# First attention: where the splits of kept weight tiles, the fetches of P tiles and one context load stand in the order of work

**Profiler page.** One profiled execution on the slowest core, in us unless ns is written; L12 is line 12 of the kernel. 1 busy time (PEld: TensorE's weight loads), 2 busy tenths in 40 slices (PEclk: granted clock), 3 DMA queues, 4 the chain that ended last, 5 costly groups with the idle time before them and its releaser, 6 DMA issues.

```text
span 3887.6 us, 63400 instructions
## 1 busy us (share of the span) xinstructions
PE 3737.7 (96%) x20588; PEld 2779.1 (71%) x20588; DVE 2703.7 (70%) x5753; ACT 2233.5 (57%) x4852; POOL 1950.1 (50%) x1981
## 2 busy tenths in 40 slices
PE   9999999999999998999999998999999989999999
PEld 6776676677777766776676766667666768888887
DVE  6666665567776767888888887888888863444334
ACT  6555555555555556878878777777777752111111
POOL 5544444434544545777777656667676642112101
PEclk9999999999999999999999999999999999999999
DMA  6666667454555566666666547666666683122210
GB/s 200 201 188 195 200 195 201 132 151 131 141 136 136 133 187 171 171 170 167 170 171 167 148 145 189 174 167 160 168 162 168 176 223 95 60 67 71 67 29 33
DMA packets 867943, 584.64 MB, mean 150 GB/s; under 512 B 641824, under 2 KB 690976, under 8 KB 866592
## 3 DMA queue, kind: packets, MB, share of 16 engines
q1 hardware_dynamic: 853648, 538.63, 51.7%
q10 hardware_dynamic: 13968, 41.95, 3.4%
HBM read 189.29 MB, written 237.50 MB: 110 GB/s over the span
## 4 chain that ended last, share of the span: by engine, by line
PE 40%; ACT 6%; POOL 6%; issue 5%; DVE 5%; DMA 1%; SPq 0%; DVEq 0%; POOLq 0%; ACTq 0%
PE psV L1599 6%; POOL QS L2436 5%; PE psT L1568 4%; PE psS L1547 4%; PE psS L1492 3%; PE psS L1494 3%; PE psS L1493 3%; PE psJ L1492 3%; ACT PR L1879 2%; PE psJ L1494 2%; PE psJ L1493 2%; PE psT L1492 2%; PE psT L1494 2%; PE psT L1493 2%; ACT plain L1898 1%
## 5 line engine op out<-in xcount | busy, mean ns | idle before, releaser
L2436 POOL TENSOR_SCALAR QS<-QK 32x1024 fp32r<-32x1024 f32 (+2 forms) x1152 | 1237.2, 1074 | 865.1 <-DVE QK L2098 435.3
L1879 ACT ACTIVATE PR<-PR,MN 128x512 f32<-128x512 f32 x1536 | 1100.9, 718 | 587.6 <-DVE MN L2080 484.0
L2080 DVE CUSTOM_DVE_ANT_0 PR<-psS,RAW 128x512 f32<-128x512 f32 x1024 | 694.0, 682 | 411.4 <-PE psS L1544 321.5
L1568 PE MATMUL psT<-ID,PR 128*128 128x128 f32 x3912 | 598.0, 276 | 63.5 <-ACT PR L1879 58.3
L1568 PEld LDWEIGHTS psT<-ID,PR 128*128 128x128 f32 x3912 | 472.3, 141 | 198.1 <-ACT PR L1879 103.8
L1599 PE MATMUL psV<-plain 128*32 128x512 f32 (+1 forms) x3072 | 508.9, 611 | 15.0 <-DMA plain<-split_rows 8.1
L1547 PE MATMUL psS<-QS 128*128 128x512 f32 x1024 | 453.4, 444 | 25.2 <-DVE PR L2084 11.1
L2084 DVE TENSOR_SCALAR_CACHE_REDUCE PR<-psS 128x512 f32<-128x512 f32 x512 | 345.3, 683 | 104.3 <-PE psS L1547 102.3
L1918 ACT ACTIVATE PR<-psS,COLS 128x512 f32<-128x512 f32 x128 | 88.3, 690 | 565.4 <-PE psS L1494 565.4
L2176 DVE COPY plain<-psT 128x512 f32<-128x512 f32 x530 | 361.6, 682 | 0.0
L1898 ACT ACTIVATE plain<-psT 128x512 f32<-128x512 f32 x448 | 263.0, 587 | 87.9 <-PE psT L1568 86.4
(11 more groups left out here) (162 smaller groups left out, 8429.0 us busy)
## 6 DMA issues: line engine op xcount, KB each, us to landing
split_rows<-plain SPq DMA_DIRECT2D x366, 256.0 KB, 2.7
split_rows<-RAW SPq DMA_DIRECT2D x192, 256.0 KB, 2.5
x<-Y SPq DMA_DIRECT2D x96, 256.0 KB, 2.4
RAW<-x SPq DMA_DIRECT2D x96, 256.0 KB, 3.5
Y<-x SPq DMA_DIRECT2D x96, 256.0 KB, 3.3
kept_c<-R SPq DMA_DIRECT2D x32, 512.0 KB, 4.1
kept<-ROWS SPq DMA_DIRECT2D x32, 512.0 KB, 3.5
R<-kept_c ACTq DMA_DIRECT2D x8, 2048.0 KB, 8.6
```

Of the source, the lines that this page charges most:

```text
L1568: mm = nc.tensor.transpose(dst[:, kt * P:(kt + 1) * P], prob(st, k)[:, kt * P:(kt + 1) * P], ID[:, :])
L1879: nc.scalar.activation(prob(st, k), prob(st, k), ACT.Exp, bias=MN[:, k % 8:k % 8 + 1], scale=-1.0, accum_out=row_sums(st, SM, g)[:, qt, j: ...
L2080: nc.vector.tensor_tensor_reduce(out=prob(st, k), in0=psS[:, n % 2], in1=FB[:, k % NT], scale=-st.scale, scalar=BIG, op0=ALU.add, op1=ALU. ...
L2436: nc.gpsimd.tensor_scalar(to, pair, 1.0, 1.0, ALU.mult, ALU.mult).then_inc(stacked, 1)
```

**Timings so far.**

| | us |
|---|---|
| median of 3 runs (lowest, highest) | 3891.62 (3890.29, 3897.64) |
| the profiled execution | 3889.44 |
| its span in the trace | 3887.6 |
| TensorE busy | 3737.7 (96%) |
| VectorE busy | 2703.7 (70%) |
| ScalarE busy | 2233.5 (57%) |
| GpSimd busy | 1950.1 (50%) |

**Reference program.**

```python
qh, kh, vh = (t @ w for t, w in ((q, w_q), (k, w_k), (v, w_v)))       # 16 heads of 64
attn = einsum('bhqd,bhkd->bhqk', qh * scale, kh) + add_attn
attn = softmax(where(mask == 0, NEG_INF, attn))
out = einsum('bhqk,bhkd->bhqd', attn, vh)
out = layernorm(out @ w_o + residual)                                  # then two attentions more, then
h = relu(x @ ff_w1.T + ff_b1); x = layernorm(x + h @ ff_w2.T + ff_b2)  # the feed-forward layer
```

**Change tried.** Four numbers in the tables of places move. In L0a, the split of a kept tile into its high half stands 3.5 slots behind the load, where it stood 1.5; the low half 4.5, where it was 3; the store 5, where it was 3.5. In L0a and L0b, the fetch of a P tile stands 4.25 slots behind its score, where it stood 3.5, with its store at 2.5 as before. The load of the fourth context tile for the next batch stands at -10, where it stood at -8.8. No instruction is added or removed.

```diff
-KEEP_AHEAD = {0: (0, 25, 6.75, (0,), (("KEEP_LOAD", 0), ("KEEP_HI", 1.5), ("KEEP_LO", 3), ("KEEP", 3.5))),
+KEEP_AHEAD = {0: (0, 25, 6.75, (0,), (("KEEP_LOAD", 0), ("KEEP_HI", 3.5), ("KEEP_LO", 4.5), ("KEEP", 5))),
...
 WIDE = {
     "TILE": (1, 2, 3, 4),
-    "SENT": (1, 1.5, 2.5, 3.5),
+    "SENT": (1, 1.5, 2.5, 4.25),
...
-    "LOAD_C": (-19.5, -19, -11.2, -8.8),
+    "LOAD_C": (-19.5, -19, -11.2, -10),
```

**Estimate beforehand.** The prediction took TensorE to bound both wide attentions. It summed 5 us for late exponentials and stacked pieces and 1.5 us for loads issued sooner to 6.5 us, giving 3885 us, range 3876 to 3893.

**Effect.** New time over old: 0.998, so close to no change.

| | before | after |
|---|---|---|
| median of 21 runs, us | 3890.72 | 3882.42 |
| lowest, highest | 3885.51, 3897.64 | 3877.15, 3891.79 |
| ratio, 95% interval | | 0.998 [0.9974, 0.9985] |
| profiled execution's span, us | 3887.6 | 3879.5 |

The change makes the kernel 0.2% faster, 8.3 us by the medians. The two profiled spans differ by 8.1 us, so the two traces can be laid side by side. TensorE runs the same products in the same order in both, so one product's start tells how far ahead the kernel after is. These are rows of the timeline of TensorE, before first, for a score product at the start of the second batch of L0b and for a projection product six batches later (start, duration, what it waited for).

A forecast was written before the change was run, and what follows sets the result against it.

The forecast's parts named there:

- the waits that the prediction counted at 5 us: TensorE's waits for late exponentials and stacked pieces, 6.5 us together, scaled down to 5 us since some have other causes.
- ScalarE's waits should almost all go: ScalarE's in-order waits for the kept tile's load, 36.5 us in 16 waits, almost all vanish with the split at 3.5 slots.
- and with them most of GpSimd's: GpSimd's waits behind ScalarE, 43.3 us in 17 waits, mostly vanish together with ScalarE's waits for the kept tile's load.
- that term, counted at nearly its whole size: TensorE's 3.1 us wait for the stacked pieces, counted as caused by stuck splits, within the 6.5 us scaled to 5.
- The term for late exponentials: TensorE's 3.4 us wait for the exponential, counted as caused by stuck splits, within the 6.5 us scaled to 5.
- 0.75 slot more should take most of the queue's 282.2 us: Sync queue between a store of P and its fetch: 2.1 us more room removes most of 142 waits of 2.0 us.
- The 1.5 us counted for loads issued sooner: Sync queue: once freer, it issues loads sooner, counted as 1.5 us of gain.
- The cost of late fetches: Later fetches and the earlier fourth context load delay products in both stages, losing 18 us: 3903 us; given little, slower 0.11.

**Why the prediction was right in time, and where its steps were off.**

The forecast was 3885 us, 6.6 us below before, range 3876 to 3893; measured were 3882.42 us, 8.3 us below. The main cause of the gain is that ScalarE no longer stands, in its order, on loads of kept weight tiles that have not landed, which had given TensorE its longest gaps in the first stage (L0a). Before, the split stood 1.5 slots behind the load, and ScalarE stood 33.8 us between 130 and 715 us on loads that had not landed, with exponentials, high halves and copies behind it in its order; after, 2.4 us. With the load alone put 2 slots earlier, and nothing else moved, that wait was 2.0 us and the kernel took 0.2% less (ratio 0.998, interval 0.9969 to 0.9991), which is the gain of the change. With the splits put back in the changed kernel the wait was 32.9 us and the gain fell to 0.09%. But the splits need something beside them: with the splits and the stores behind them moved and nothing else, the wait was 0.7 us and the kernel took only 0.08% less (interval 0.9983 to 1.0002), as other loads came late in the queue and TensorE stood behind those. In the change the later fetches hold that off.

That 6.6 us lies so near to 8.3 us is in part luck. Of the waits that the prediction counted at 5 us, 3.7 us went; gains and losses that it did not count, some 7 us of other waits, up to 3.4 us of the clock, 4 us of waits for fetches, 2 us of residual and context halves and 2 us of the second stage (L0b), nearly cancelled.

- **"ScalarE's waits should almost all go": right**, 36.5 to 2.4 us between 60 and 1400 us.
- **"and with them most of GpSimd's": wrong.** GpSimd's wait for ScalarE's high half went from 43.3 to 44.5 us. GpSimd comes to its own step ahead of ScalarE whether or not the load has landed: in the kernel with the load alone put earlier ScalarE's wait is 2.0 us and GpSimd's still 35.8 us (41.7 us before, both from 130 to 715 us). The change also put GpSimd's step nearer to ScalarE's, 1 slot behind it instead of 1.5, and the longest such wait rose from 8.7 to 11.1 us. TensorE did not wait more for it: its wait for the stacked pieces that GpSimd makes stayed near (3.1 to 2.6 us), so that term, counted at nearly its whole size, was mis-sized: it brought 0.5 us.
- **The term for late exponentials, right** (3.4 to 0.2 us).
- **The term that was missing** is the larger: TensorE's waits for a group that VectorE scales (4.7 to 1.2 us), for the group's halves (3.2 to 0 us), and the clock. The halves go with ScalarE's wait: 0 us too with the splits moved alone. The scaled group does so in part: 3.2 us were left there, in two pieces, the longer one behind a late context tile. A single gap of 3.33 us, behind a stuck split, was followed by 6 us at a granted clock of 0.50; L0a held 10.2 us at the lower level before and 3.4 us after, which is up to 3.4 us of the 9.8 us that L0a won. The Trainium skill states the same two levels, 1.2 GHz after idle time and 2.4 GHz when busy (TensorE: Matmul & The Clock Gate, Part 1: The HAM clock gate).
- **"0.75 slot more should take most of the queue's 282.2 us": wrong.** That wait fell to 190.9 us, and all waits of the queue from 60 to 1400 us add up to 737 us before and 738 us after: it stands waiting for over half of those 1340 us in both, and what counts is which issue comes late. The wait was moved to the side loads (70.2 to 132.4 us, ahead of L1429), the kept stores (25.0 to 43.9 us) and the kept loads (1.9 to 18.6 us).
- **The 1.5 us counted for loads issued sooner was too small.** The moved split drags the store of the kept tile with it, to 1.75 slots ahead of the next tile's load, which waits for it, and the queue stood longer at that store too, for GpSimd's half. With the splits moved alone that wait went from 24.6 to 32.2 us (130 to 715 us), the residual loads behind came late, TensorE stood 7.6 us behind them, and the kernel was only 0.08% faster. In the whole change that is 1.3 us, and with the fetches alone put back it is 6.3 us and half the gain is gone (ratio 0.999). So beside moved splits the later fetches brought some 4 us or more, though the intervals overlap. The later fetches are not the only way: with the splits moved and the tile's load 0.75 slot later, no fetch moved, the ratio was 0.9974.
- **The cost of late fetches, which the prediction named as the way to the other side, came**, but small: TensorE's wait for a fetch rose from 1.6 to 5.6 us in three pieces, not the 18 us feared.
- **L0b gave 2 us back**, which the prediction did not see. It did not in the profile with the fetches put back, so it takes the later fetches; the early context load alone does not do it. With the splits put back and the later fetches kept, L0b gave 1.6 us back. How it comes about is in the last section.

The sum by the two traces: TensorE's waits between 130 and 715 us, with the one for VectorE's last weight halves (1.5 us, just outside that window in the kernel before) left out, are 21.4 us before and 16.4 us after, 5.0 us less; the clock gives up to 3.4 us; that is 8.4 of the 9.8 us by which L0a came ahead, and 2 us of L0b go off again. Over all runs the clock's part is near that: on the chip where the change was timed again, the mean granted clock was 0.9933 before (15 runs) and 0.9939 for the change (9 runs), by which some 2.3 us are the clock's, an estimate (0.0006 of 3890 us).

**What to carry to other kernels.**

In lists that each engine runs in order, a consumer has to stand behind its load by the time that the load takes to be issued and to land in the worst batch, not in the usual one, and the place behind it is what pays for a miss. When a step is moved later, follow what hangs on it: the store behind the split moved too, came close to the next load of the same buffer, and held back loads of others in the queue, until that was made up as well (with a later load, or with later fetches, the gain was there). Read TensorE's gaps with what follows them: one gap of 3.33 us was followed by 6 us at half clock. In L0a of all eight profiles each stretch at the lower clock began within about 1 us of the end of one of TensorE's long gaps, of 1.94 to 5.02 us. Not every such gap had one: a gap of 3.09 us had one with the splits moved alone, and one of 3.07 us in the same place had none with the fetches put back. So a few long gaps can cost more than many short ones of the same sum, but by how much changes from run to run.

**What the runs showed of the hardware.**

A VectorE subtraction with two SBUF inputs took 0.68 us or 1.08 us by what GpSimd did at the moment. These are VectorE and GpSimd rows of the same step in L0b, before, then after:

```profile
899.81 0.68 DVE L2033 TENSOR_TENSOR R<-Y,R 128x512 fp32r<-128x512 f32 x1
```

```profile
900.37 1.05 POOL L2460 TENSOR_SCALAR plain<-PR 128x1024 uint16<-128x1024 uint16 x1 [1.22 <-issue]
```

```profile
890.04 1.08 DVE L2033 TENSOR_TENSOR R<-Y,R 128x512 fp32r<-128x512 f32 x1
```

```profile
889.55 1.05 POOL L2460 TENSOR_SCALAR plain<-PR 128x1024 uint16<-128x1024 uint16 x1 [0.15 <-POOL QS L2436]
```

Before, GpSimd's split of a P tile starts when VectorE's step is nearly over; after, ScalarE no longer waits 0.96 us for the context tile, so the exponential and the split come earlier, and VectorE's step runs into it and ends 0.4 us later. TensorE then waits 0.28 us for it (at 891.18 us), and its lead shrinks by 0.4 to 0.8 us in each of five of six batches. The step repeats in every batch of L0b: in the last six it took 1.08 to 1.19 us each time in the kernel after, and 0.68 or 0.69 us each time with the fetch put back, where ScalarE still waits for context tiles (17.0 us from 770 to 1400 us, against 1.0 us in the kernel after). The Trainium skill states that VectorE and GpSimd share a port pair under "an **exclusive lock**" when a VectorE operation has two SBUF inputs and GpSimd's reads SBUF (SBUF — State Buffer, section SBUF: two separate sides). These rows agree that the two get in each other's way: VectorE's step starts with 0.56 us of GpSimd's left and takes 0.40 us longer. So an engine freed off the path cost 2 us on it.

Runs of one kernel spread over 12 to 17 us (3885.51 to 3897.64 in the first 21 runs of before), more than any gain here; differences below 0.1% could not be settled with 12 runs.
